# Opening of a fused attention and expert block: another order of the first reads, and weight splits in parts

### What is the reference?

```python
def _L0_xattn_ref(queries, keys, values, mask, Wq, bq, Wk, bk, Wv, bv, Wo, bo):
    q = split_heads(queries @ Wq + bq)
    k = split_heads(keys @ Wk + bk)
    v = split_heads(values @ Wv + bv)
    scores = jnp.einsum('bhqd,bhkd->bhqk', q, k) / jnp.sqrt(jnp.float32(HD))
    scores = jnp.where(mask, jnp.float32(-1000000000000000.0), scores)
    attn = jax.nn.softmax(scores, axis=-1)
    ctx = jnp.einsum('bhqk,bhkd->bhqd', attn, v)
    return ctx.transpose(0, 2, 1, 3).reshape(b, sq, d) @ Wo + bo

x = x + jnp.tanh(g_xattn[0]) * _L0_xattn_ref(_layernorm(x), ctx, ctx, mask, Wq, bq, Wk, bk, Wv, bv, Wo, bo)
x = x + jnp.tanh(g_ffn[0]) * _L0_ffn_ref(_layernorm(x), ...)   # one of 8 experts per batch
```

### What does the change do?

The first transfers are put in this order on SP's queue: x of batch 0, the first 128 columns of Wq, context of batch 0 into `prob` (not into the tile that x used), the first 128 columns of Wk, all of Wv, the other columns of Wq. The mask, the other columns of Wk, and Wo are read by GpSimd's queue, each after an earlier transfer. The splits follow the same parts: the first columns of Wq before the loop, those of Wk, then Wv and the rest of Wq in late slots of iteration -1, the rest of Wk at the start of batch 0, and Wo in quarters in its slots 1 to 4. TensorE waits for the part that each product needs. The first four matmuls of the second Q product of batch 0 move from slot 31 of iteration -1 to slot 0 of batch 0. For group 0 of batch 0, head 0 of q_stack is filled as soon as q is there, and k_stack after it.

```diff
         consts_in = sem("consts_in")
-        w_in = [sem(f"w_in{k}") for k in range(4)]
+        part_in = {part: sem(f"w_in_{part}") for part in ("q0", "k0", "v", "q", "k", "wo")}
+        x_first = [sem(f"x_first{t}") for t in range(TT)]
+        ctx_first = [sem(f"ctx_first{t}") for t in range(TT)]
         ident_ready, pool_consts = sem("ident_ready"), sem("pool_consts")
...
...
         R_BANK = (1, 2, 1, 1)
+        first, rest = slice(0, P), slice(P, D)
+        every = [slice(None)] * 3
+        wq_raw, wk_raw, wv_raw, wo_raw = (pT[:, k] for k in range(4))
+        PARTS = {"q0": (wq, wq_raw, (*every[:2], first)), "k0": (wk, wk_raw, (*every[:2], first)), "v": (wv, wv_raw, tuple(every)),
+                 "q": (wq, wq_raw, (*every[:2], rest)), "k": (wk, wk_raw, (*every[:2], rest)),
+                 **{f"wo{t}": (wo, wo_raw, (every[0], t, every[2])) for t in range(DT)}}
+        N_PART = {part: n + 1 for n, part in enumerate(PARTS)}
+        UPPER_AT = {22: "k0", 25: "v", 27: "q"}
+        LOWER_AT = {16: "q0", 24: "k0", 28: "v", 29: "q"}
+        WO_AT = {1: "wo0", 2: "wo1", 3: "wo2", 4: "wo3"}
         SCALED = {16: 0, 22: 1, 27: 2, 3: 3}
...
         NORMALISE = {18: (0, 1), 19: (2, 3)}
-        WEIGHTS_AT = 22
         MASK_AHEAD = 31
...
...
             return [(2 * h + half, h, half) for h in range(H) for half in range(2)]
+        def came(loaded, first_loaded, n, t):
+            return (first_loaded[t], 16) if isinstance(n, int) and n == 0 else (loaded[t], 16 * n)
...
...
         def sync(sp, opening):
-            for k, w in enumerate((Wq, Wk, Wv, Wo)):
-                if k == 1:
-                    sp.wait_ge(x_loaded[TT - 3], 16)
-                if k == 2:
-                    sp.wait_ge(ctx_loaded[TT - 1], 16)
-                sp.dma_start(pT[:, k], w.rearrange("(t p) n -> p t n", p=P)).then_inc(w_in[k], 16)
+            def raw(part, w, dst, cols):
+                sp.dma_start(dst[:, :, cols], w.rearrange("(t p) n -> p t n", p=P)[:, :, cols]).then_inc(part_in[part], 16)
+            for t in range(TT):
+                sp.dma_start(tile[:, t], x[0, t * P:(t + 1) * P]).then_inc(x_first[t], 16)
+            raw("q0", Wq, wq_raw, first)
+            for t in range(TT):
+                sp.dma_start(prob[:, t], ctx_in[0, t * P:(t + 1) * P]).then_inc(ctx_first[t], 16)
+            raw("k0", Wk, wk_raw, first)
+            raw("v", Wv, wv_raw, slice(0, D))
+            raw("q", Wq, wq_raw, rest)
+            def stack_rows(stack, from_halves, order, j):
+                for b in range(BLK):
+                    sp.dma_start(stack[b * HD:(b + 1) * HD, j].bitcast(F32),
+                                 from_halves[order[b]][j * HD:(j + 1) * HD].bitcast(F32)).then_inc(stacked[j], 16)
+            def first_heads():
+                sp.wait_ge(qk_evac, n_qk(0, 0, 0))
+                stack_rows(q_stack, q_st, Q_HALF, 0)
+                sp.wait_ge(qk_evac, n_qk(0, 0, 1))
+                stack_rows(k_stack, k_st, K_HALF, 0)
...
...
                         stack_head(i, g, j)
-                for j in range(G) if nxt else ():
+                if not cur and nxt:
+                    first_heads()
+                for j in range(0 if cur else 1, G) if nxt else ():
                     stack_head(i + 1, 0, j)
...
...
                     pool.dma_start(dst, src.partition_broadcast(P)).then_inc(consts_in, 16)
+            def late_loads():
+                pool.wait_ge(ctx_first[TT - 1], 16)
                 pool.dma_start(mask8, mask[0, 0].rearrange("(t p) k -> p t k", p=P)).then_inc(mask_loaded, 16)
+                pool.wait_ge(part_in["v"], 16)
+                pool.dma_start(wk_raw[:, :, rest], Wk.rearrange("(t p) n -> p t n", p=P)[:, :, rest]).then_inc(part_in["k"], 16)
+                pool.wait_ge(part_in["q"], 16)
+                pool.dma_start(wo_raw[:], Wo.rearrange("(t p) n -> p t n", p=P)).then_inc(part_in["wo"], 16)
...
...
                     load_to_add(i, cur)
-                if cur and not prev:
-                    pool.wait_ge(bo_ready, 1)
-                if nxt:
+                if nxt and cur:
                     load_x(i, TT - 2, prev, cur)
...
...
                         store(i - 1, t)
-                    if nxt and t < TT - 2:
+                    if nxt and cur and t < TT - 2:
                         load_x(i, t, prev, cur)
...
...
                     rstds(i + 1)
-                    for t in range(TT):
+                    if not cur:
+                        late_loads()
+                    for t in range(TT) if cur else ():
                         load_ctx(i + 1, t)
+                    if cur and not prev:
+                        pool.wait_ge(bo_ready, 1)
                 elif cur:
...
...
                     if kind == "ct":
-                        wait(pe, ctx_loaded[k], 16 * (n + 1))
+                        wait(pe, *came(ctx_loaded, ctx_first, n, k))
                         full, read = ct_full, (ct_evac, n_tok(n, k))
...
                         full, read = xt_full, (xt_evac, n_tok(n, k))
+                    src = prob if kind == "ct" and isinstance(n, int) and n == 0 else tile
                     for t in range(DT):
-                        mm = nc.tensor.transpose(out[:, t * P:(t + 1) * P], tile[:, k, t * P:(t + 1) * P], ident[:])
+                        mm = nc.tensor.transpose(out[:, t * P:(t + 1) * P], src[:, k, t * P:(t + 1) * P], ident[:])
                 if part[1] == ALL:
...
             def body(i, prev, cur, nxt):
-                if cur and not prev:
-                    pe.wait_ge(w_split, 4)
                 if cur:
...
...
                         n = batch_of(kind, k, slot, i, prev, cur, nxt)
+                        if (kind, k) == ("q", 1) and not cur:
+                            n = None
+                        if (kind, k) == ("q", 1) and cur and not prev and part[0] == 4:
+                            part = [0, part[1]]
+                            last[2] = (qk_evac, n_qk(0, 0, 0))
                         if n is not None:
-                            if not cur and nxt and kind in ("q", "k", "v"):
-                                pe.wait_ge(w_split, "qkv".index(kind) + 1)
+                            if not prev and kind in ("q", "k", "v"):
+                                part_of = kind if kind == "v" or k or slot < 24 else kind + "0"
+                                pe.wait_ge(w_split, N_PART[part_of])
                             job(kind, k, b, part, n)
...
...
                         transposes(i, h, 0)
+                    if slot == 6 and cur and not prev:
+                        pe.wait_ge(w_split, N_PART["wo3"])
                     if not nxt:
...
...
         def scalar(act, opening):
-            def upper(k):
-                act.wait_ge(w_in[k], 16)
-                nc.scalar.activation((wq, wk, wv, wo)[k][0][:], pT[:, k], ACT.Copy).then_inc(w_hi, 1)
-            upper(0)
-            act.wait_ge(consts_in, 16 * 5)
-            nc.scalar.activation(gate[:, 1:2], gate[:, 0:1], ACT.Tanh).then_inc(gate_ready, 1)
+            def upper(part):
+                w, raw, where = PARTS[part]
+                act.wait_ge(part_in[part[:2] if part in WO_AT.values() else part], 16)
+                nc.scalar.activation(w[0][where], raw[where], ACT.Copy).then_inc(w_hi, 1)
+            upper("q0")
...
...
                 if cur and not prev:
-                    upper(2)
-                    upper(3)
+                    upper("k")
                 for slot, h, half in slots():
...
...
                             job(kind, k, b, n)
-                    if slot == WEIGHTS_AT and not cur and nxt:
-                        upper(1)
+                    if not cur and nxt and slot in UPPER_AT:
+                        upper(UPPER_AT[slot])
+                    if not cur and nxt and slot == 24:
+                        act.wait_ge(consts_in, 16 * 5)
+                        nc.scalar.activation(gate[:, 1:2], gate[:, 0:1], ACT.Tanh).then_inc(gate_ready, 1)
+                    if cur and not prev and slot in WO_AT:
+                        upper(WO_AT[slot])
                     if half == 1 and h % G == 0:
...
...
         def vector(dve, opening):
-            def lower(k):
-                dve.wait_ge(w_hi, k + 1)
-                w = (wq, wk, wv, wo)[k]
-                nc.vector.tensor_tensor(w[1][:], pT[:, k], w[0][:].bitcast(F32), ALU.subtract).then_inc(w_split, 1)
-            lower(0)
+            def lower(part):
+                w, raw, where = PARTS[part]
+                dve.wait_ge(w_hi, N_PART[part])
+                nc.vector.tensor_tensor(w[1][where], raw[where], w[0].bitcast(F32)[where], ALU.subtract).then_inc(w_split, 1)
...
...
             def statistics(n, t, place):
-                wait(dve, x_loaded[t], 16 * (n + 1))
+                wait(dve, *came(x_loaded, x_first, n, t))
                 nc.vector.bn_stats(bnst[:, t], tile[:, t]).then_inc(bn_done, 1)
...
...
             def body(i, prev, cur, nxt):
```

(16 more changed lines are left out.)

### Where does the old version spend its time?

One profiled execution on the slowest core, in us unless ns is written; L12 is line 12 of the kernel. 1 busy time (PEld: TensorE's weight loads), 2 busy tenths in 40 slices (PEclk: granted clock), 3 DMA queues, 4 the chain that ended last, 5 costly groups with the idle time before them and its releaser, 6 DMA issues.

```text
span 2820.7 us, 51002 instructions
## 1 busy us (share of the span) xinstructions
PE 2705.9 (96%) x15264; PEld 2103.6 (75%) x15264; DVE 1781.7 (63%) x3836; ACT 2012.6 (71%) x3477; POOL 370.9 (13%) x487
## 2 busy tenths in 40 slices
PE   6899999999999999999999999989999999999999
PEld 5676777777767777677777776757888888888887
DVE  5666656666566665666656656576666675676663
ACT  5878778787787787877878878775556565665553
POOL 1011111111111111111111111021100011001100
PEclk9999999999999999999999999989999999999999
DMA  5233323333233332333333324242233322322231
GB/s 158 71 89 103 102 81 97 97 95 103 67 108 90 98 96 79 111 90 91 94 97 96 104 70 114 78 137 102 90 128 115 115 89 100 138 104 104 89 139 41
DMA packets 139064, 280.13 MB, mean 99 GB/s; under 512 B 37248, under 2 KB 37248, under 8 KB 138816
## 3 DMA queue, kind: packets, MB, share of 16 engines
q1 hardware_dynamic: 116688, 206.78, 24.1%
q0 software_dynamic: 22256, 72.12, 8.3%
HBM read 144.55 MB, written 33.55 MB: 63 GB/s over the span
## 4 chain that ended last, share of the span: by engine, by line
PE 84%; DVE 5%; issue 4%; ACT 3%; DMA 2%; SPq 2%; DVEq 0%; POOL 0%; ACTq 0%; POOLq 0%
PE f_lin L898 30%; PE a_lin L386 22%; PE a_psT L357 13%; PE a_psC L368 8%; PE a_psS L349 7%; DMA a_k_stack<-a_k_st_lo 2%; DVE a_prob L539 2%; ACT a_pT L480 1%; PE a_lin L378 1%; ACT a_prob L471 1%; PE a_lin L422 1%; SPq L230 1%; PE f_lin L905 1%; DVE a_k_st_lo L547 1%; SPq L231 1%
## 5 line engine op out<-in xcount | busy, mean ns | idle before, releaser
L539 DVE CUSTOM_DVE_ANT_0 a_prob<-a_psS,a_maskb 128x512 f32<-128x512 f32 x1024 | 666.4, 688 | 662.8 <-PE a_psS L349 633.4
L471 ACT ACTIVATE a_prob<-a_prob,a_nbias 128x512 f32<-128x512 f32 x1024 | 732.0, 717 | 111.5 <-DVE a_nbias L539 96.9
L480 ACT ACTIVATE a_pT<-a_psT 128x1024 f32<-128x1024 f32 x512 | 523.8, 1023 | 108.7 <-PE a_psT L357 104.6
L357 PE MATMUL a_psT<-a_ident,a_prob 128*128 128x128 f32 x4096 | 542.3, 276 | 56.2 <-ACT a_pT L480 54.6
L357 PEld LDWEIGHTS a_psT<-a_ident,a_prob 128*128 128x128 f32 x4096 | 470.1, 142 | 135.4 <-ACT a_pT L480 72.9
L349 PE MATMUL a_psS<-a_k_stack,a_q_stack 96*128 96x512 f32 x1024 | 373.1, 442 | 19.4 <-DMA a_k_stack<-a_k_st_lo 11.9
L368 PE MATMUL a_psC<-a_pT,a_v 128*32 128x512 f32 x2048 | 236.9, 603 | 6.1 <-ACT a_pT L480 6.1
L898 PE MATMUL f_lin<-f_hT_hi,f_w_hi 128*128 128x512 f32 x512 | 203.6, 398 | 0.6 <-issue 0.6
L898 PE MATMUL f_lin<-f_hT_lo,f_w_hi 128*128 128x512 f32 x512 | 199.5, 390 | 0.0
L898 PE MATMUL f_lin<-f_hT_hi,f_w_lo 128*128 128x512 f32 x512 | 199.5, 390 | 0.0
L898 PE MATMUL f_lin<-f_xnT_hi,f_w_lo 128*128 128x512 f32 x512 | 199.3, 389 | 0.0
(11 more groups left out here) (152 smaller groups left out, 4616.2 us busy)
## 6 DMA issues: line engine op xcount, KB each, us to landing
f_raw<-in_L_ffn_W SPq DMA_DIRECT2D x128, 512.0 KB, 5.7
a_q_stack<-a_q_st_hi SPq DMA_DIRECT2D x512, 64.0 KB, 2.0
a_k_stack<-a_k_st_hi SPq DMA_DIRECT2D x512, 64.0 KB, 2.0
a_tile<-in_x POOLq DMA_DIRECT2D x96, 256.0 KB, 4.1
a_tile<-in_ctx POOLq DMA_DIRECT2D x64, 256.0 KB, 3.0
a_q_stack<-a_q_st_lo SPq DMA_DIRECT2D x256, 64.0 KB, 2.0
a_k_stack<-a_k_st_lo SPq DMA_DIRECT2D x256, 64.0 KB, 2.0
f_base<-x SPq DMA_DIRECT2D x16, 1024.0 KB, 5.7
```

What stands on the lines that cost most here:

```text
L357: mm = nc.tensor.transpose(psT[:, qt % 2, kt * P:(kt + 1) * P], prob[:, qt, kt * P:(kt + 1) * P], ident[:])
L471: nc.scalar.activation(prob[:, qt], prob[:, qt], ACT.Exp, bias=nbias[:, h % 2, qt:qt + 1], scale=-1.0, accum_out=rsum[:, qt, h:h + 1]).the ...
L480: nc.scalar.activation(out, psT[:].rearrange("p q (k c) -> p q k c", k=TT), ACT.Copy).then_inc(t_evac, 1)
L539: nc.vector.tensor_tensor_reduce(prob[:, qt], psS[:, qt % 2], maskb[:, qt], -SCALE, 3e38, ALU.add, ALU.min, nbias[:, h % 2, qt:qt + 1]).th ...
```

### How long did it take before?

| | before |
|---|---|
| median of 3 runs | 2823.58 us (2819.82 to 2833.01) |
| profiled execution, its own time | 2822.23 us |
| span of the profile | 2820.7 us |
| PE busy | 2705.9 us (96%) |
| ACT busy | 2012.6 us (71%) |
| DVE busy | 1781.7 us (63%) |
| POOL busy | 370.9 us (13%) |

### Did it help?

The edit hardly moved the run time (-0.32%).

The changed kernel took 2818.24 us (median of 20 runs, 2808.31 to 2824.5) where the kernel before took 2826.1 us beside it (median of 20, 2815.73 to 2838.37). The ratio is 0.9968, 95% interval 0.9953 to 0.9983: 9.0 us by the ratio, 7.9 us by the medians, and less than 0.5%.

What follows compares the result with a forecast made beforehand. In the opening the chain of weight loads and splits, not TensorE, was the limit; TensorE is busy most of the rest. Gains of 5, 3 and 1 us, less 1.5 lost: 2823.6 - 9 + 1.5 = 2816 us, range 2809 to 2823.

Steps and rivals of the forecast that it cites:

- What starts earlier ends earlier: After the opening: TensorE is busy most of the rest, so an earlier start gives an earlier end.
- x first: Opening, first statistics: with x first on its queue they start near 5.3 us instead of 10.32; 5 us gone.
- Context in its own place keeps the lead: Opening: context is there when x's last transposes are done, so x's gain is not lost to its 3.0 us load.
- Wk in parts: Opening: a quarter of Wk's split takes about 1.1 us instead of 4.2; 3 us gone.
- Wv's upper half ahead: Opening: Wv's upper half moves ahead of group 0's reads, mainly its lower half stays in the chain; 1 us gone.
- The loss: Just behind the first score: four Q matmuls and late splits of Wk and Wo give back 1.5 us.
- the other side: First heads: ScalarE falls 3.3 us behind, a late Wk or Wo part holds TensorE some 7 us more; 2825 us.
- the 9 us of the sum: Opening: the gains of 5, 3 and 1 us together, putting the first score near 35.5 us.

### Why was the prediction right, and which of its steps missed?

**The cause of the gain.** The opening up to the first score became 9.25 us shorter (it starts at 35.09 us, 44.34 before), and all that follows is the same work, which carries the lead to the end. Shown: with the whole opening of the changed kernel held back by 25.7 us, batch 1 began 26.2 us later and the kernel took 0.52% more than the kernel before (0.33 to 0.72%), where the change alone took 0.32% less (0.17 to 0.47%): about 24 us for 25.7, give or take 7. "What starts earlier ends earlier", the step on which the forecast of 2816 us rested, is right; the median was 2818.24 us, inside 2809 to 2823 and, as forecast, faster by less than 0.5%.

**Why one pair of profiles shows nothing of it.** The two profiled executions end 0.4 us apart. The lead is there at batch 1 (9.6 us) and is lost in steps, mostly at one place of the loop's body, where TensorE waits twice in short order and is then at times granted half the clock: in 3 of batches 1 to 14 in the kernel before, in 8 in the changed kernel. At batch 9 that came behind waits of 1.29 and 0.59 us, where the kernel before kept the full clock behind 1.29 and 0.82. Compared at one mean granted clock, the other runs agree with the opening's lead. Their median times (those of the kernel before are the 13 runs beside the held-back one; they were not taken beside those of the changed kernel):

| granted clock | before | changed | changed, opening held 25.7 us |
|---|---|---|---|
| 0.990 | 2828.7 (4 runs) | 2821.7 (4) | 2849.6 (1) |
| 0.991 | 2827.4 (1) | 2819.5 (2) | 2848.1 (1) |
| 0.992 | 2825.8 (1) | 2818.6 (6) | 2843.7 (2) |

The change is worth 7.0, 7.9 and 7.2 us at one clock, and holding the opening back costs 27.9, 28.6 and 25.1 us. The profiled execution of the kernel before (2822.2 us at 0.992) is not in the table and does not fit it: its time is that of the changed kernel's profiled execution (2821.9 us, also at 0.992). Straight lines of one slope through all the runs, with that execution among them, give an estimate of 7.4 us for the change and 25.9 us for the held opening, each with a standard error of 0.9 us. The lead once the first heads had passed was 7.4 us, and the net gain forecast was 7.5; the later rise to 9.6 us came from that execution of the kernel before, which had a slower transfer into a stack (4.89 against 2.96 us) and a granted clock of 0.91 from 80 to 100 us.

**x first: 5 us forecast, 3.1 measured, and the place in the queue gave none of it.** The prediction rightly saw the two half splits of Wq ahead of the first statistics, and expected x, now read first, to let them start 5 us earlier, near 5.3 us. They started at 7.24 in place of 10.32 us. But x landed no earlier than before: at 7.22 us, where in the kernel before it had landed at 6.81 and then lay until VectorE had split Wq, at 10.32. So the 3.1 us came from the split that no longer stands ahead of the statistics, as the timelines show; no run moved it alone. With Wq read ahead of x on the same queue the statistics started at 10.68, so x must not stand behind Wq there; but that is not how the kernel before read it. The step that failed is thus the landing of x: I took its three tiles to land like 1 MB of Wq, near 5.3 us. The statistics begin with the third tile of the queue, while the first two had landed at 3.58 and 4.34 us; with the tiles read in the order in which they are used, the last statistics would end near 8.8 in place of 10.5 us (an estimate from these landings and 0.79 us for each tile, not run).

**Context in its own place keeps the lead: a smaller matter than forecast.** The prediction wanted the place so that the lead is not lost to context's load of 3.0 us. With context read again into x's tile, as the tile came free, TensorE waited 1.07 us for it, and context's transposes came 5.19 us behind those of x in place of 4.26: the place is worth 0.9 us. In that kernel x landed 1.8 us sooner, and so context's transposes (16.40 against 17.28 us) and the first score (34.42 against 35.09 us) were earlier all the same.

**Wk in parts: 3 us forecast, 1.5 when undone alone.** With all of Wk split in the opening the K product started 1.5 us later. I read the two halves (1.81 + 2.29 us in the chain before) as time that would fall out of it, but part of that is covered by the Q product. The lead grew by 2.8 us up to the last transposes of context (2.64 to 5.47 us), as TensorE waited 0.15 us there and not 2.90; with Wk whole it waited 1.07 us. So most of that wait went by the place of the split and not by its size: the lower half of Wk stands on VectorE behind the context tile that TensorE waits for, where the kernel before had it ahead. No run moved the place alone.

**TensorE's clock: not in the prediction.** In the kernel before, TensorE waited 2.90 us ahead of the last transposes of context, and the last eight matmuls of the Q product then took 3.5 us (from 26.80 us), at a granted clock of 0.58 from 26.5 to 30.5 us. In the changed kernel the clock is 1.00 there and they took 2.1 us (from 21.17 us). The lead grows by 1.6 us at this place, from 5.5 to 7.1 us, with no instruction taken away. The Trainium skill, "TensorE: Matmul & The Clock Gate", section "What's actually happening", says that this clock has a throttled and a full state and that recent activity releases it; the trace agrees so far that the half clock came with a wait, of 2.90 us there and of 3.76 us ahead of the changed kernel's V product.

**Wv's upper half ahead: 1 us forecast, 1.15 measured** (lead 7.05 at the K product, 8.2 at the V product; in the chain 1.81 us of the upper half fell out and 0.75 us of another split came in). Another 1.05 us by the first score are the four Q matmuls moved behind it, paid soon after.

**The loss: 1.5 us forecast, 1.85 measured** by head 2 (9.25 to 7.4). With the rest of Wk and all of Wo split ahead of the first score, head 2 came 1.16 us earlier and the first score was unmoved, so these splits are 1.16 us of it. The rest, 0.7 us, is less than the four matmuls took in their new place (0.93 us), and no run moved them alone. ScalarE did not fall behind further: the lead stayed at 7.4 us up to 91 us, and the 2825 us of the other side did not come.

So it was luck that the 9 us of the sum met the 9.25 measured. The lead was 2.6 us at the first transposes of x, where 5 were forecast; 2.8 came by the last transposes of context, mostly by the place of Wk's split; 1.6 by the clock, which was not foreseen; 1.15 by Wv; and 1.05 by four matmuls that were only put off. That a shorter opening reaches the end whole was no luck.

**Left open.** Why one execution is granted half the clock where another, behind waits of the same length, is not was not settled. Nor was what slows x's third tile: it took 5.30 us in the changed kernel, 3.46 with no context behind it, where the other reads were also issued earlier, and 3.71 with the same reads behind it but the whole opening held back, when the biases had long been read.

### What carries over to other kernels?

A lead won in the opening of a kernel that is busy to the end on one engine reaches the end nearly whole, as the held opening showed (25.7 us put in, some 24 to 26 measured at the end), but measure it by the start of the first full-rate work and by many runs, and not by the end of one profile, whose clock can hide it. Before you move a read, look at what its first user waited for: here x lay in its tile for 3.5 us while VectorE split a weight that was not yet needed. Before you credit a split or a wait with its length, look at what the next engine could do meanwhile, and whether its place in the queue is the matter and not its size. Splits that must happen at some time can go where both of their engines idle; here that moved the third head 1.16 us forward, and what of it reaches the end was not shown.

### What did the runs show of the hardware?

The spread of the runs follows TensorE's mean granted clock: over the 20 runs of the changed kernel, 0.989 came with 2824.5 us and 0.995 with 2808.31 us, and a straight line through all 20 falls by about 2.4 us for each 0.001. The gain of 8 us is half of that spread of 16 us, so single runs do not show it.

Transfers of one size differ widely by what else is under way. The third 256 KB tile of x took 5.30 us in the changed kernel and 3.46 us in the kernel with no context behind it; with context in x's tile, 64 KB from one tile to another took 6.89 us among megabyte reads, where the median over the kernel before is 2.0. The Trainium skill, "DMA: Bandwidth & Descriptors", section "Issuing engines are not separate DMA queues", says that all such transfers run on the same 16 engines and interleave, whoever issued them; these rows agree: SyncE issued the 64 KB at 27.48 us, GpSimd had issued four reads of x from 21.13 us on, and those took 10.2 us to land.
